# Attention and feed-forward kernel: orders of steps, a form of the normalising, and who issues some moves

### What is the reference?

```python
def _L0_attn_ref(x, W_K, W_Q, W_V, W_O):
    k = einsum('ihd,bpd->biph', W_K, x)          # q, v alike
    scores = einsum('biph,biqh->biqp', k, q)
    masked = scores * mask - 1e10 * (1.0 - mask)
    attn = softmax(masked / sqrt(d_head), axis=-1)
    z = einsum('biqp,biph->biqh', attn, v)
    return einsum('df,bqf->bqd', W_O, z_flat)

def _L0_ffn_ref(x, w1, w2, w3):
    hidden = sigmoid(_bitlinear(x, w1)) * _bitlinear(x, w2)
    return _bitlinear(hidden, w3)                # weights quantised to -1, 0, 1

x = x + _L0_attn_ref(_layernorm(x), W_K, W_Q, W_V, W_O)
x = x + _L0_ffn_ref(_layernorm(x), w1, w2, w3)
```

### What does the change do?

It changes orders of steps in the lists of TensorE, ScalarE and VectorE: at the start L of the first quarter stands ahead of N of the third on VectorE, L of the second quarter ahead of the second weight on ScalarE, V (0, 3) between the scores of head 0 on TensorE, V (1, 3) ahead of QK (2, 2), and some of VectorE's transposes of heads 0 and 1 behind the next scores; in each head both products QK (1, 0) and (1, 1) stand ahead of O; at the end half 1 of head 14 is evicted and projected ahead of half 1 of head 15. The normalising becomes a scalar_tensor_tensor with the scale as a broadcast operand. In head 1 GpSimd issues the moves of one block row instead of two. The lists cut to their changed lines:

```diff
-POOL_FROM, POOL_HEADS = 2, 2
+POOL_FROM = (2, 3)
+POOL_HEADS = len(POOL_FROM)
...
 PE_BEFORE = [
...
-    ("V", 0, 2), ("QK", 0, 1), ("QK", 0, 2), ("S", 0, 0), ("S", 0, 1), ("S", 0, 2), ("S", 0, 3), ("V", 0, 3), ("QK", 1, 0),
+    ("V", 0, 2), ("QK", 0, 1), ("QK", 0, 2), ("S", 0, 0), ("S", 0, 1), ("V", 0, 3), ("S", 0, 2), ("S", 0, 3), ("QK", 1, 0),
...
-    ("QK", 2, 0), ("QK", 2, 1), ("QK", 2, 2), ("V", 1, 3),
+    ("QK", 2, 0), ("QK", 2, 1), ("V", 1, 3), ("QK", 2, 2),
...
 PE_HEAD = [
...
-    ("QK", 1, 0), ("O", -2, 0), ("QK", 1, 1), ("O", -2, 1), ("QK", 1, 2), ("V", 0, 1),
+    ("QK", 1, 0), ("QK", 1, 1), ("O", -2, 0), ("QK", 1, 2), ("O", -2, 1), ("V", 0, 1),
...
 PE_AFTER = [
...
-    ("AV", 15, 4), ("AV", 15, 5), ("L", 4, 0), ("O", 15, 1), ("O", 14, 1), ("UP", 0, 0), ("UP", 0, 1), ("UP", 0, 2),
+    ("AV", 15, 4), ("AV", 15, 5), ("L", 4, 0), ("O", 14, 1), ("O", 15, 1), ("UP", 0, 0), ("UP", 0, 1), ("UP", 0, 2),
...
 ACT_BEFORE = [
-    ("W", 0, 0), ("L", 0, 0), ("W", 0, 1), ("L", 1, 0), ("V", 0, 0), ("L", 2, 0), ("V", 0, 1), ("L", 3, 0), ("QK", 0, 0),
-    ("V", 0, 2), ("QK", 0, 1), ("QK", 0, 2), ("S", 0, 0), ("S", 0, 1), ("W", 0, 2), ("S", 0, 2), ("W", 0, 3), ("V", 0, 3),
+    ("W", 0, 0), ("L", 0, 0), ("L", 1, 0), ("W", 0, 1), ("V", 0, 0), ("L", 2, 0), ("V", 0, 1), ("L", 3, 0), ("QK", 0, 0),
+    ("V", 0, 2), ("QK", 0, 1), ("QK", 0, 2), ("S", 0, 0), ("W", 0, 2), ("S", 0, 1), ("S", 0, 2), ("W", 0, 3), ("V", 0, 3),
...
-    ("QK", 2, 2), ("PH", 0, 2), ("V", 1, 3), ("PH", 0, 3), ("W", 1, 5),
+    ("V", 1, 3), ("QK", 2, 2), ("PH", 0, 2), ("PH", 0, 3), ("W", 1, 5),
...
 ACT_HEAD = [
...
 ACT_AFTER = [
...
-    ("T", 15, 5), ("SIG", 0, 0), ("AE", 15, 1), ("L", 4, 0), ("AE", 14, 1), ("UP", 0, 0), ("UP", 0, 1), ("UP", 0, 2),
-    ("HI", 0, 0), ("HI", 0, 1), ("UP", 0, 3), ("UP", 0, 4), ("HI", 0, 2), ("UP", 0, 5), ("HI", 0, 3), ("HI", 0, 4), ("L", 5, 0),
+    ("T", 15, 5), ("SIG", 0, 0), ("AE", 14, 1), ("AE", 15, 1), ("L", 4, 0), ("UP", 0, 0), ("UP", 0, 1), ("HI", 0, 0),
+    ("UP", 0, 2), ("HI", 0, 1), ("UP", 0, 3), ("UP", 0, 4), ("HI", 0, 2), ("UP", 0, 5), ("HI", 0, 3), ("HI", 0, 4), ("L", 5, 0),
...
 DVE_BEFORE = [
-    ("N", 0, 0), ("N", 1, 0), ("NA", 0, 0), ("NA", 1, 0), ("N", 2, 0), ("L", 0, 0), ("L", 1, 0), ("N", 3, 0), ("NA", 2, 0),
+    ("N", 0, 0), ("N", 1, 0), ("NA", 0, 0), ("NA", 1, 0), ("L", 0, 0), ("N", 2, 0), ("L", 1, 0), ("N", 3, 0), ("NA", 2, 0),
...
-    ("QK", 0, 2), ("S", 0, 1), ("TR", 0, 0), ("TR", 0, 1), ("S", 0, 2), ("S", 0, 3), ("TR", 0, 2), ("V", 0, 3), ("TR", 0, 3),
+    ("QK", 0, 2), ("S", 0, 1), ("TR", 0, 0), ("S", 0, 2), ("TR", 0, 1), ("S", 0, 3), ("TR", 0, 2), ("V", 0, 3), ("TR", 0, 3),
...
-    ("TR", 1, 1), ("S", 1, 2), ("S", 1, 3), ("V", 1, 2), ("TR", 1, 2), ("QK", 2, 0), ("TR", 1, 3), ("R", 1, 0), ("QK", 2, 1),
-    ("QK", 2, 2), ("V", 1, 3),
+    ("S", 1, 2), ("TR", 1, 1), ("S", 1, 3), ("V", 1, 2), ("TR", 1, 2), ("QK", 2, 0), ("TR", 1, 3), ("R", 1, 0), ("QK", 2, 1),
+    ("V", 1, 3), ("QK", 2, 2),
...
 DVE_HEAD = [
...
-    ("AE", -2, 0), ("V", 0, 0), ("R", 0, 0), ("QK", 1, 0), ("O", -2, 0), ("QK", 1, 1), ("O", -2, 1), ("QK", 1, 2),
+    ("AE", -2, 0), ("V", 0, 0), ("R", 0, 0), ("QK", 1, 0), ("QK", 1, 1), ("O", -2, 0), ("QK", 1, 2), ("O", -2, 1),
...
 DVE_AFTER = [
...
-    ("T", 15, 3), ("T", 15, 4), ("O", 14, 0), ("N", 4, 0), ("T", 15, 5), ("NA", 4, 0), ("AE", 15, 1), ("L", 4, 0),
-    ("AE", 14, 1), ("O", 15, 1), ("O", 14, 1), ("N", 5, 0), ("UP", 0, 0), ("UP", 0, 1), ("UP", 0, 2), ("NA", 5, 0),
-    ("HI", 0, 0), ("HI", 0, 1), ("UP", 0, 3), ("UP", 0, 4), ("HI", 0, 2), ("HI", 0, 3), ("HI", 0, 4), ("L", 5, 0), ("UP", 0, 5),
-    ("UP", 1, 0), ("UP", 1, 1), ("HI", 0, 5), ("HI", 1, 0), ("HI", 1, 1), ("UP", 1, 2), ("UP", 1, 3), ("OUT", 0, 0),
-    ("HI", 1, 2), ("UP", 1, 4), ("HI", 1, 3), ("UP", 1, 5), ("HI", 1, 4), ("HI", 1, 5), ("OUT", 1, 0),
+    ("T", 15, 3), ("T", 15, 4), ("O", 14, 0), ("N", 4, 0), ("T", 15, 5), ("NA", 4, 0), ("AE", 14, 1), ("AE", 15, 1),
+    ("L", 4, 0), ("O", 14, 1), ("O", 15, 1), ("UP", 0, 0), ("N", 5, 0), ("UP", 0, 1), ("HI", 0, 0), ("UP", 0, 2), ("HI", 0, 1),
+    ("NA", 5, 0), ("UP", 0, 3), ("UP", 0, 4), ("HI", 0, 2), ("HI", 0, 3), ("HI", 0, 4), ("L", 5, 0), ("UP", 0, 5), ("UP", 1, 0),
+    ("UP", 1, 1), ("HI", 0, 5), ("HI", 1, 0), ("HI", 1, 1), ("UP", 1, 2), ("UP", 1, 3), ("OUT", 0, 0), ("HI", 1, 2),
+    ("UP", 1, 4), ("HI", 1, 3), ("UP", 1, 5), ("HI", 1, 4), ("HI", 1, 5), ("OUT", 1, 0),
...
-            return 16 * NB * (NB * n - (NB - POOL_FROM if b < POOL_HEADS else 0))
+            return 16 * NB * (NB * n - (NB - POOL_FROM[b] if b < POOL_HEADS else 0))
...
             eng.dma_start(turned[t % 2][c * BLK:(c + 1) * BLK, a * ROW:(a + 1) * ROW],
-                          probs[t % 2][a * BLK:(a + 1) * BLK, c * ROW:(c + 1) * ROW]).then_inc(moved_by_pool[t] if t < POOL_HEADS and a >= POOL_FROM else moved[t % 2], 16)
+                          probs[t % 2][a * BLK:(a + 1) * BLK, c * ROW:(c + 1) * ROW]).then_inc(moved_by_pool[t] if t < POOL_HEADS and a >= POOL_FROM[t] else moved[t % 2], 16)
...
-                for a in range(POOL_FROM if t < POOL_HEADS else NB):
+                for a in range(POOL_FROM[t] if t < POOL_HEADS else NB):
...
-                    for a in range(POOL_FROM, NB):
+                    for a in range(POOL_FROM[t], NB):
...
-                            act.wait_ge(moved_by_pool[h - 2], 16 * NB * (NB - POOL_FROM))
+                            act.wait_ge(moved_by_pool[h - 2], 16 * NB * (NB - POOL_FROM[h - 2]))
...
-                            act.wait_ge(moved_by_pool[h], 16 * NB * (NB - POOL_FROM))
+                            act.wait_ge(moved_by_pool[h], 16 * NB * (NB - POOL_FROM[h]))
...
-                        ve.tensor_scalar(normed[:, ln_blocks(h)[b], :], x[:, b0 + b, :], mean_var[:, at[b], 0:1], rstd[:, at[b]:at[b] + 1],
-                                         ALU.subtract, ALU.mult).then_inc(ln_normed[h], 1)
+                        ve.scalar_tensor_tensor(out=normed[:, ln_blocks(h)[b], :], in0=x[:, b0 + b, :], scalar=mean_var[:, at[b], 0:1],
+                                                in1=rstd[:, at[b]:at[b] + 1].to_broadcast([P, D]), op0=ALU.subtract,
+                                                op1=ALU.mult).then_inc(ln_normed[h], 1)
...
```

### What did one profiled run look like?

How to read it: one execution, slowest core, us unless ns; L and a number is a source line. 1 busy time by engine, 2 the same in 40 slices (tenths; PEclk the granted TensorE clock), 3 DMA queues, 4 the chain that set the end, 5 groups by cost and what they waited for, 6 DMA issues and landing times.

```text
span 292.8 us, 5274 instructions; the slowest of 8 cores (291.6 to 292.8 us)
## 1 busy us (share of the span) xinstructions
PE 282.7 (97%) x1776; PEld 255.1 (87%) x1776; DVE 218.5 (75%) x445; ACT 187.6 (64%) x363; POOL 187.6 (64%) x159
## 2 busy tenths in 40 slices
PE   7798999999999999999999999999999999899995
PEld 7777988788989998998989898999999989798994
DVE  4958688787786878686877777777868786576874
ACT  2357587868677666766767667667675657664452
POOL 3603849692909789796969697969697817281100
PEclk9999999999999999999999999999999999999999
DMA  6851655586745444546545354765252414200002
GB/s 147 252 149 37 163 126 149 126 236 151 213 116 127 112 105 131 132 118 188 135 129 127 99 123 129 178 157 125 72 134 71 113 47 113 67 2 1 2 0 72
DMA packets 19594, 34.23 MB, mean 117 GB/s; under 512 B 4592, under 2 KB 6640, under 8 KB 19568
## 3 DMA queue, kind: packets, MB, share of 16 engines
q1 hardware_dynamic: 19056, 32.59, 43.5%
q0 software_dynamic: 512, 1.31, 1.7%
HBM read 13.70 MB, written 0.52 MB: 49 GB/s over the span
## 4 chain that ended last, share of the span: by engine, by line
PE 86%; DVE 4%; POOL 4%; issue 3%; ACT 2%; DMA 1%; ACTq 0%; DVEq 0%; POOLq 0%
PE pj L791 44%; PE scores L791 17%; PE z_bank L905 16%; PE scores L937 4%; PE pj L947 2%; POOL probsT_lo L542 2%; PE scores L873 1%; PE z_bank L890 1%; POOL arena L420 1%; DMA arena<-xk 1%; DVE scores L725 1%; PE pj L858 1%; DVE arena L706 1%; ACT probs L623 1%; DVE stats L695 0%
## 5 line engine op out<-in xcount | busy, mean ns | idle before, releaser
L542 POOL TENSOR_TENSOR probsT_lo<-arena,probsT_hi 128x1024 fp32r<-128x1024 f32 (+3 forms) x60 | 92.2, 1566 | 54.0 <-ACT probsT_hi L634 54.0
L623 ACT ACTIVATE probs<-scores,neg_max 128x256 f32<-128x256 f32 (+3 forms) x60 | 47.7, 795 | 29.1 <-DVE neg_max L725 29.1
L725 DVE CUSTOM_DVE_ANT_0 scores<-scores,hidden_keys 128x256 f32<-128x256 f32 (+1 forms) x64 | 52.6, 825 | 14.0 <-PE scores L791 13.9
L734 DVE STREAM_TRANSPOSE probs<-probs 128x256 f32<-128x256 f32 (+3 forms) x60 | 50.6, 843 | 14.2 <-ACT probs L623 14.1
L634 ACT ACTIVATE probsT_hi<-arena 128x1024 fp32r<-128x1024 f32 (+3 forms) x60 | 42.3, 733 | 0.0
L791 PE MATMUL pj<-xT_hi,w_qk_hi 128*128 128x512 f32 x96 | 38.4, 400 | 0.5 <-POOL w_qk_lo L506 0.5
L791 PE MATMUL pj<-xT_lo,w_qk_hi 128*128 128x512 f32 x96 | 37.8, 394 | 0.0
L791 PE MATMUL pj<-xT_hi,w_qk_lo 128*128 128x512 f32 x96 | 37.4, 390 | 0.0
L791 PE MATMUL pj<-w_v_hi,xT_hi 128*128 128x256 f32 x128 | 36.3, 283 | 0.4 <-DVE xT_lo L676 0.3
L791 PE MATMUL pj<-w_v_hi,xT_lo 128*128 128x256 f32 x128 | 36.2, 283 | 0.0
L791 PE MATMUL pj<-w_v_lo,xT_hi 128*128 128x256 f32 x128 | 36.1, 282 | 0.0
(11 more groups left out here) (112 smaller groups left out, 696.9 us busy)
## 6 DMA issues: line engine op xcount, KB each, us to landing
arena<-probs SPq DMA_DIRECT2D x224, 80.0 KB, 2.1
raw_qkv<-wqkv SPq DMA_DIRECT2D x24, 256.0 KB, 3.8
raw_ff<-w SPq DMA_DIRECT2D x3, 704.0 KB, 6.8
raw_o<-wo SPq DMA_DIRECT2D x8, 256.0 KB, 3.3
raw_ff<-w SPq DMA_DIRECT2D x2, 640.0 KB, 6.2
arena<-probs POOLq DMA_DIRECT2D x16, 80.0 KB, 2.8
arena<-xk SPq DMA_DIRECT2D x4, 256.0 KB, 4.4
stream<-xq SPq DMA_DIRECT2D x1, 512.0 KB, 5.4
```

Of the source, the lines that this page charges most:

```text
L542: gp.tensor_tensor(turned_probs("lo", r), cells_of(turned[h % 2], r), turned_probs("hi", r).bitcast(f32), ALU.subtract).then_inc(pl_done, 1)
L623: sc.activation(cells_of(probs[h % 2][:, :], i), by_cell(src), ACT.Exp, bias=neg_max[:, h, i:i + 1], scale=-1.0, accum_out=row).then_inc(s ...
L725: ve.tensor_tensor_reduce(out=tile, in0=tile, in1=hidden_keys[:, S - keys_of(i):], scale=1.0, scalar=LARGEST, op0=ALU.add, op1=ALU.min, ac ...
L734: ve.transpose(own, own).then_inc(tr_done, 1)
```

### How fast was the old version?

| | us |
|---|---|
| time, median of 3 executions (lowest to highest) | 294.84 (294.81 to 294.91) |
| the profiled execution's own time | 294.59 |
| its span, slowest core (cores 291.6 to 292.8) | 292.8 |
| busy: TensorE matmuls | 282.7 (97%) |
| busy: VectorE | 218.5 (75%) |
| busy: ScalarE | 187.6 (64%) |
| busy: GpSimd | 187.6 (64%) |
| TensorE busy of the stretch 11 to 21 us | 9.97 of 10.00 |
| the same, 21 to 36 us | 14.23 of 15.00 |
| the same, 36 to 60 us | 23.35 of 24.00 |
| the same, 60 to 254 us | 193.77 of 194.00 |
| the same, 254 to 272 us | 16.17 of 18.00 |

### Did it help?

The kernel needs nearly the same time, 0.33% less.

| | us |
|---|---|
| before, median of 7 executions (lowest to highest) | 294.83 (294.58 to 295.10) |
| changed, median of 7 executions; lowest | 294.08; 293.57 |
| ratio, 95% interval | 0.9967 (0.9956 to 0.9979) |
| spans of the 8 cores in the profiled execution, before | 291.6 to 292.8 |
| the same, changed | 290.3 to 291.9 |

The change makes the kernel 0.33% faster, some 1.0 us. Forecast were 2.4 us, and the forecast range ended at 293.9 us.

What follows compares the result with a forecast made beforehand. Gains were bounded by TensorE's idle time in the first 30 us, near 53 and near 270 us. Terms 0.3 + 0.7 + 0.5 + 1.2 = 2.7 us off 294.84, 2.4 kept: 292.4 us, 8 times in 10 between 291.3 and 293.9.

Steps and rivals of the forecast that it cites:

- Start: First 30 us: first V about 1.5 us earlier, most given back by the third quarter's late scale; 0.3 us won.
- Scores of head 0: TensorE's 0.7 us wait for the first exponential: a V product of 1.4 us between the scores fills it; 0.7 us.
- Head 2's weights: Near 53 us: four of GpSimd's eight moves go to SyncE, so the w_qk_lo wait goes; 0.5 us.
- Swapping QK and O: In the heads: meets no wait, gives nothing; as strongest way to slower, 0.25 us in each of 13 heads, 3.3 us.
- End: Near 270 us: head 14's half evicted first, its last output product runs directly behind the transposes; 1.2 us.

### Why was the prediction right in direction and wrong in size?

**The main cause.** The change made the kernel 0.33% faster (294.08 us) instead of bringing it to 292.4 us because of one swap on ScalarE: the conversion of the qk weight's high part was put behind the eviction of x's second quarter. With that swap alone put back the kernel took 292.5 us, 0.9926 of the kernel before instead of 0.9967. The chain, on the slowest core, is this: ScalarE, in its list's order, idles 1.5 us until the second quarter is normalised and transposed; the weight's high part then comes at 10.79 instead of 9.16 us; GpSimd splits it (1.29 us); only behind the split, in GpSimd's fixed order, comes the third quarter's scale; VectorE normalises at 14.00 instead of 12.48 us, and TensorE's transposes of that quarter start 8.37 us after the first normalising instead of 7.43. From there on TensorE carries the loss to the end, as it is nearly always busy. The swap costs so much because x's second quarter is itself late on these cores: one of its two normalising instructions is held up by GpSimd. With only that hold removed, and the swap kept, the kernel took 292.75 us.

**Start: forecast 0.3 us won, measured 0.93 us lost on the cores that set the time.** This is the step that failed. The prediction counted 1.5 us won at the first V projection and "most of this" given back by the third quarter. It saw that the third quarter's scale would stand behind a later split, but never priced how much later: it took the quarter to come about as before ("can hardly come earlier"), and it came 1.5 us later. Three things went wrong:

- The second normalising pair was put at 0.9 us in the new form, against 1.76 before. It took 1.89 to 1.90 us on four of eight cores. The 1.76 us were never the form's own length: one of the two instructions is held (0.48 us becomes 1.49 in the new form) where it starts while GpSimd's first weight split runs. With that split made to wait for the pair, it took 0.88 us on all eight cores and the kernel 292.75 us. With the old form it was held all the same, at 1.67 to 1.80 us.
- So the weight's conversion, now behind that pair, its transposes (9.61 us) and the eviction (10.30 us), came late by the whole hold. On cores without a hold the edits at the start still cost 0.61 us.
- The first V was forecast 1.5 us earlier and came 0.27 us earlier on core 0 (10.96 to 10.69). The low part did pass the statistics, from 10.25 to 9.47, but TensorE's list has the second quarter's transposes, which wait for the held pair, and six small matmuls behind them ahead of that V. In the kernel before, TensorE stood idle for only 0.30 us there, so no more than that could be won from the low part.

The new form (0.88 us a pair against 0.73) costs 0.36 us at the start of a core with a held pair; with it undone alone the kernel took 293.01 us. VectorE's new order helps: with the swap on ScalarE undone but the new order and form kept, the start took 7.08 us against 7.43 before on two of three such cores (7.44 on the third). So without the swap the start would have won some 0.35 us, near the forecast 0.3, though not for the forecast's reasons; the swap cost 1.3.

**Scores of head 0: forecast 0.7 us by a V product in TensorE's wait for the first exponential, measured 1.26.** The mechanism was right and the size too small. The wait's row says 0.73, but it is counted from the end of the last matmul's modelled span, 22.19 us, while in a full pipeline the next 512-wide matmul starts 0.24 us behind the one before it, here at 22.04; the scores in fact started at 22.92, so 0.88 us were open. Smaller gaps in the later scores, some 0.4 us together, went too. No run put this edit back alone; the 1.26 us are the whole stretch from the third quarter's transposes to head 1's first projection, and the rows place them here.

**Head 2's weights, by four moves taken from GpSimd: forecast 0.5 us.** With eight moves on GpSimd again the middle of the kernel, from head 1's first projection to head 14's scores, is 0.8 us longer and TensorE waits 1.1 us for w_qk_lo. The forecast took the wait as it stood before, but TensorE now gets from x's third quarter to head 1's first projection 1.26 us sooner, and so would have to wait longer for the same weight.

**Swapping QK and O: forecast nothing.** With the old order back the middle is 0.65 us longer. "Meets no wait" missed a wait of 0.16 us in the trace before, ahead of head 0's first output product (z of head 0 is split late on VectorE); with the rest of the change that wait grows to 0.86 us, and the new order fills it with a projection. Still, the middle did not shrink: it is 0.16 us longer than before, with new waits of 0.5 us on probsT_lo and 0.3 us on k_lo. So the two edits do not add to the gain of head 0's scores, they keep most of it from being given back here; each was undone alone, not both together. From the third quarter's transposes to head 14's scores, 1.10 us were won where 1.2 were forecast. That the sum is near is luck, as each of its terms is off.

**End: forecast 1.2 us by evicting head 14's half first, measured 1.22** to the start of the feed-forward part: head 14's output product starts at 268.93, directly behind the transposes, and the waits of 0.62 and 0.26 us are gone. No run put this edit back alone. Then 0.31 us were lost up to the end, which the forecast left out. With the old form alone put back this stretch was 0.13 us shorter, but it differs by as much between runs of one form, so neither that share nor the rest is settled.

The sum on a core with a held pair, from the start to the end: +0.93 - 1.26 + 0.16 - 1.22 + 0.31 = -1.08 us.

### What carries over to other kernels?

An engine that works through a fixed list passes a delay on to everything behind it: before a step is moved ahead, ask what the steps that it passes release on the other engines, here a weight whose split stood in front of a scale. An idle time in the trace is what an engine loses at its present pace; when something ahead of it is sped up, waits that were small or nothing grow (here 0.16 to 0.86 us), and edits that looked worthless earn something. Where one instruction of several alike takes three times as long on some cores and not on others, look at what runs beside it before its form is blamed.

### What did the runs show of the hardware?

A normalising instruction of VectorE (128x256 f32, all operands in SBUF) that starts while GpSimd runs its 128x512 subtraction is held until that ends: 0.48 us becomes 1.48 to 1.55 (scalar_tensor_tensor), 0.41 becomes 1.34 to 1.48 (tensor_scalar). On core 3 of the changed kernel the subtraction ran from 7.78 to 9.22 us, and the second instruction of the pair from 8.02 to 9.51:

```profile
7.78 1.44 POOL L507 TENSOR_TENSOR w_v_lo<-raw_qkv,w_v_hi 128x512 fp32r<-128x512 f32 x1 [0.20 <-ACT w_v_hi L594]
8.02 1.49 DVE L707 SCALAR_TENSOR_TENSOR arena<-arena,mean_var,rstd 128x256 f32<-128x256 f32 x1
```

Over the eight profiled kernels, 64 such pairs, 29 were held. In 60 of the 64 the rule tells which: held where one of the two instructions starts while the subtraction runs. In the other four an instruction started 0.02 to 0.07 us ahead of the subtraction and was held all the same. With the subtraction moved away 0 of 8 were held. On core 7 of the changed kernel an instruction that had started 0.10 us ahead of the subtraction ran at its full pace.

The Trainium skill, "VectorE: DVE Perf Modes", section "Two Vector instructions with no wait between them", says that an instruction with two tensor inputs in SBUF reads the second through an interface that VectorE shares with GpSimd, and that a form in a two-port mode does so with its one input. By that the new form does not escape the hold, the broadcast scale being such a second input, nor does the old one where it runs in such a mode (no row here names the mode). The runs agree: both forms were held, by about 1.0 us. The Trainium skill's "Advanced Engine Details and Errata", section "VectorE Performance Modes", says that GpSimd's instructions and VectorE's two-port ones block each other; here the block goes both ways in either form. The subtraction took 1.26 or 1.27 us on the changed kernel's cores 0, 4 and 6, where at most 0.15 us of a VectorE instruction was left when it started, 1.33 us on core 1, where 0.19 us was left, and 1.44 to 1.52 us on cores 2, 3, 5 and 7, where 0.32 to 0.39 us was left (core 7: the pair ended at 7.24 + 0.88 = 8.12, the subtraction started at 7.74 and took 1.51). In the old form, with 0.32 us left, it took 1.46 us.

Which cores are held is a matter of some 0.1 us, set by when the first x and the first weight land: three to five of eight cores in each of the seven kernels that leave the subtraction where it was. It decided 1.0 us of a core's time in the changed kernel (8.37 us at the start against 7.36), and since the time is that of the slowest core, one held core is enough to lose it.
